# The layers' loop: TensorE's first feed-forward block goes between the transposes of q and k, ScalarE's row norm between the copies of q and k

## The chip, the core and the metric

The kernel runs on one core of a Trainium2 chip. The metric is the time of one execution on the device, in microseconds (us). TensorE (PE) does matmuls and transposes, VectorE (DVE) elementwise work and reductions, ScalarE (ACT) activations and copies, GpSimd (POOL) elementwise work, SyncE (SP) issues the transfers. Each engine works off its own list of instructions in order, and waits for another engine by a semaphore. SBUF is the memory that the engines work from, PSUM the one that TensorE writes to.

## What is computed

16 sequences of 512 rows and 256 channels go through an attention whose softmax runs over the queries, then a layer norm, then two layers (`DEPTH = 2`), and a last layer norm over the sum with the two layers' input. The change touches only the two layers. One layer:

```
h = shift_token(x)
q, k, v = split(h @ wqkv)                 # 8 heads of 64
q, k = l2norm(q) * qs, l2norm(k) * ksc    # then rotary tables
o = softmax(q k^T over this window of 128 rows and the one before) v
x = x + o @ wo
h = layernorm(shift_token(x)) * lg + lb
a, g = split(h @ w1 + b1)                 # 2 x 682
x = x + (a * gelu(g)) @ w2 + b2
```

## The kernel before

The first third of the span is the first attention; the function `layers` does the rest. It handles 2 x 16 sequences of 4 tiles of 128 rows: 128 tiles, numbered T = 4 n + w_, where n counts the sequences through both layers and w_ is the tile in its sequence. The order of work on each engine is written out by hand: each engine's function has a routine `one(n, ...)` with a loop over w_, whose calls stand in the order in which that engine executes them. Work of four ages is interleaved in one turn T: the attention of tile T, the end of the attention and the output projection of tile T-1, the layer norm of tile T-2, the projections to q, k and v of tile T+1, and the feed-forward of the sequence before (`feed`: three blocks a tile, `hidden(T, 0..2)`, 12 matmuls of 256 columns each, the last of every second tile 6, into `F0` or `F1`).

Numbers in float32 are multiplied as two parts, high and low: ScalarE copies the high part, VectorE subtracts it from the value and so gets the low part, and TensorE multiplies three pairs of parts.

The start of a turn, where the change lies:
- VectorE, at the end of turn T-1: the value of the last feed-forward block (`value`, L1352), then `scale_k` (L1322), which scales the rotated k by its norm; then `final_norm` (L1493, two instructions, only in turns w_=1 and w_=3 whose finished half belongs to the second layer, so just before turns w_=2 and w_=0); then the row statistics of tile T-2 (L1451 to L1457) and the output sum (L1464). GpSimd makes `rstd` of the statistics (L1127).
- VectorE, in turn T: `shift` from `rstd` (L1403), the inverse row sums (L1408), `low_qkT` for q and for k (both L1329), `value` of block 0, `low_hT` (L1364 to L1367), `oT` (L1419), and so on.
- TensorE, in turn T: transposes of q (L1639), of k (L1643, awaits `scale_k`), `hidden(T, 0)` (L1611), `times_v` of the second half of tile T-1 (L1583), `transpose_h` (x of tile T+1, L1520; the normed rows `hn` of tile T-2, L1524), `scores` of the first half (L1562, awaits both `low_qkT`), then the spread of the inverse sums (L1658, awaits ScalarE's copy `b_oU`, L1242), the projection to q (L1542), and so on. The block `hidden(T, 0)` uses `F0`, which the last block of turn T-1 used before it, and awaits that its value has been taken.
- ScalarE, in turn T: the copy of q (L1230), of k (L1232), `layernorm` (two instructions on L1165, await VectorE's `shift`), `gate` of block 0 (L1196), the copies of h^T (L1139 to L1143, await `transpose_h`), `oU` (L1242), `hnT` (L1156), and so on. In even turns ScalarE also does the gelu (L1258).

Of the kernel before, what the change touches and what calls it, by code (L numbers as in the profile page):

```python
# [16 lines left out]
TILES = SEQ // P  # L17
# [10 lines left out]
def need(engine, sem, value):  # L28

    if not (isinstance(value, int) and value <= 0):  # L30
        engine.wait_ge(sem, value)
# [725 lines left out]
def layers(nc, ctx, x_a, x_b, y_out, w, W, raw, wo, consts):  # L757
# [185 lines left out]
    def tile_exists(t):  # L943
        return not isinstance(t, int) or 0 <= t < ALL_TILES

    def seq_exists(n):
        return not isinstance(n, int) or 0 <= n < ALL_SEQS
# [185 lines left out]
    def _(act):  # L1133
# [26 lines left out]
        def layernorm(t, p, w2_, par2):  # L1160

            act.wait_ge(s_lsh, t + 1)
            need(act, s_hT, t + 3)
            for dst, src in ((hn[:, 0:P], x2[par2][:, w2_, 0:P]), (hn[:, P:CH], hs[:, w2_])):
                last = nc.scalar.activation(dst, src, ACT.Identity, bias=shift[p][:, 0:1], scale=rstd[p][:, 0:1])  # L1165
            last.then_inc(s_hn, 1)
# [56 lines left out]
        def one(n, par, r, layer):  # L1223
            for w_ in range(TILES):
                T = TILES * n + w_
                p = w_ % 2
                live, feed = tile_exists(T), seq_exists(n - 1)
                if live:
                    act.wait_ge(s_qkT, 2 * T + 1)
                    nc.scalar.activation(qT[:, HIGH], X[0][:].rearrange("p (b q) -> p b q", q=P), ACT.Copy).then_inc(s_qkTe, 1)  # L1230
                    act.wait_ge(s_qkT, 2 * T + 2)
                    nc.scalar.activation(kT[:, HIGH, :, p], X[1][:].rearrange("p (b q) -> p b q", q=P), ACT.Copy  # L1232
                                         ).then_inc(s_qkTe, 1)
                if tile_exists(T - 2):
                    layernorm(T - 2, p, (w_ - 2) % TILES, par if w_ >= 2 else 1 - par)
                if feed:
                    gate(T, 0, w_, layer)
                if tile_exists(T + 1) or tile_exists(T - 2):
                    evacuate_hT(T, w_)
                if tile_exists(T - 1):  # L1240
                    act.wait_ge(s_AV, T)
                    nc.scalar.activation(oU[:], M[:].rearrange("p (b q) -> p b q", q=P), ACT.Copy).then_inc(s_oU, 1)  # L1242
                if tile_exists(T - 2):
                    evacuate_hnT(T, n, w_, layer)
                if live:
                    exps(T, w_, 0)
                if tile_exists(T + 1):
                    squares(T + 1)
                if live:
                    act.wait_ge(s_PT, 2 * T + 1)  # L1250
                    evacuate_PT(w_, 0)
                if w_ % 2 == 0:
                    h, d = (1, 2) if w_ == 0 else (0, 1)
                    m = n - d
                    if seq_exists(m):

                        act.wait_ge(s_Fg, 3 * (TILES * m + 2 * h + 2))
                        nc.scalar.activation(g_sb[h][0:HC, 0:CHUNKS - 1], g_sb[h][0:HC, 0:CHUNKS - 1], ACT.Gelu)  # L1258
                        nc.scalar.activation(g_sb[h][0:LAST, CHUNKS - 1], g_sb[h][0:LAST, CHUNKS - 1], ACT.Gelu
                                             ).then_inc(s_ge, 1)  # L1260
                if feed:
                    gate(T, 1, w_, layer)
                if w_ % 2 == 0:
                    nc.scalar.preload_act_table_set("natural_log_exp_and_others")  # L1264
                if tile_exists(T + 1):
                    guess_norms(T + 1)
                if live:
                    exps(T, w_, 1)
                if tile_exists(T + 1):
                    evacuate_v(T + 1, (w_ + 1) % TILES)  # L1270
                if feed:
                    gate(T, 2, w_, layer)
                if live:
                    act.wait_ge(s_PT, 2 * T + 2)
                    evacuate_PT(w_, 1)
                if split_at(n, w_) is not None:
                    split_high(split_at(n, w_))
# [15 lines left out]
        def evacuate_PT(w_, hf):  # L1293
            nc.scalar.activation(PT[hf][:, :, keys(w_)], SB[:, :, keys(w_)], ACT.Copy).then_inc(s_PTe, 1)  # L1294
# [206 lines left out]
    def _(pe):  # L1501
# [127 lines left out]
        def one(n, par, r, layer):  # L1629
            for w_ in range(TILES):  # L1630
                T = TILES * n + w_
                live, feed = tile_exists(T), seq_exists(n - 1)

                counts["next"] = 16 * (r + 1 + par)
                tile_parity["next"] = (w_ + 1) % 2
                if live:
                    pe.wait_ge(s_qr, T + 1)
                    for b in range(PAIRS):
                        last = nc.tensor.transpose(X[0][:, b * P:(b + 1) * P], t1[0][:, 2 * b:2 * b + 2].rearrange("p h d -> p (h d)"), ident[:])  # L1639
                    last.then_inc(s_qkT, 1)  # L1640
                    pe.wait_ge(s_kr, T + 1)
                    for b in range(PAIRS):
                        last = nc.tensor.transpose(X[1][:, b * P:(b + 1) * P], t1[1][:, 2 * b:2 * b + 2].rearrange("p h d -> p (h d)"), ident[:])  # L1643
                    last.then_inc(s_qkT, 1)
                if feed:
                    hidden(T, 0, w_, layer)
                if tile_exists(T - 1):
                    n1, w1_ = back(n, w_, 1)
                    times_v(T - 1, w1_, 1)
                if tile_exists(T + 1) or tile_exists(T - 2):  # L1650
                    transpose_h(T, n, w_, par)
                if live:
                    scores(T, w_, 0)
                if tile_exists(T - 1):
                    pe.wait_ge(s_rw, T)
                    pe.wait_ge(s_oU, T)
                    for b in range(IH):
                        last = nc.tensor.transpose(M[:, b * P:(b + 1) * P], rwide[:, b * P:(b + 1) * P], ident[:])  # L1658
                    last.then_inc(s_R, 1)
                if tile_exists(T + 1):  # L1660
                    projection_ready(T + 1, layer(0 if w_ < 3 else 1))
                    project(0, s_q)
                if tile_exists(T - 1):
                    pe.wait_ge(s_oTn, T)
                    if T - 1 == TILES * SEQS:
                        pe.wait_ge(s_wo_loaded, 16)
                    for b in range(IH):
                        last = nc.tensor.matmul(M[:, 0:CH], oT[:, b], wo[:, b], start=(b == 0), stop=(b == IH - 1))  # L1668
                    last.then_inc(s_wo, 1)
                if tile_exists(T + 1):  # L1670
                    project(1, s_k)
                if live:
                    transpose_probs(T, w_, 0)
                if feed:
                    hidden(T, 1, w_, layer)
                if live:
                    scores(T, w_, 1)
                    need(pe, s_x2, T)
                    pe.wait_ge(s_ve, T + 1)
                    times_v(T, w_, 0)  # L1680
                if tile_exists(T + 1):
                    project(2, s_v)
                if feed:
                    hidden(T, 2, w_, layer)
                h, t, d, m = output_tile(n, w_)
                if seq_exists(m):
                    pe.wait_ge(s_ul[t], 2 * m + h + 1)
                    if (h, t) == (0, 0) and m % SEQS == 0:
                        pe.wait_ge(s_split, SPLITS.index(("w2", m // SEQS)) + 1)
                    if feed:  # L1690
                        pe.wait_ge(s_Fa, 3 * (T - TILES) + 2)
                    else:
                        pe.wait_ge(s_xo, T - 7)
                    for c in range(CHUNKS):
                        for a, b in PART_PAIRS:
                            last = nc.tensor.matmul(F[1][:, t], u_parts[:, a, c], w2[:, b, c],  # L1696
                                                    start=(c == 0 and (a, b) == PART_PAIRS[0]),
                                                    stop=(c == CHUNKS - 1 and (a, b) == PART_PAIRS[-1]))
                    last.then_inc(s_w2, 1)
                if live:  # L1700
                    transpose_probs(T, w_, 1)
# [83 lines left out]
```

## Time and profile before

| | |
|---|---|
| median of 3 runs | 4078.7 us (4073.8 to 4080.7) |
| the profiled execution | 4080.2 us, span 4078.3 us |
| TensorE matmul busy | 3877.4 us (95%) |
| TensorE weight load busy | 3289.1 us (81%) |
| VectorE busy | 3042.1 us (75%) |
| ScalarE busy | 2907.3 us (71%) |
| GpSimd busy | 2497.7 us (61%) |
| mean granted TensorE clock | 0.988 |

The span runs from the first to the last instruction; the execution's own time is 1.9 us more. The ends of matmuls are modelled and neighbouring groups overlap by some hundredths, so starts are the numbers to compare. In the timeline, a bracket gives the time that the engine sat idle before a row, and who released it.

### The profile page before, as it was taken

How to read it: one execution, taken by the hardware profiler on the slowest of the kernel's cores; microseconds unless marked ns; L12 is line 12 of the kernel's file. 1: busy time of each engine (PE TensorE's matmuls, PEld its weight loads, DVE VectorE, ACT ScalarE, POOL GpSimd, SP SyncE). 2: the span in 40 equal slices, each digit the busy share in tenths (PEclk: the TensorE clock that was granted, in tenths of full speed). 3: DMA queues.
4: the chain of work that ended last, by engine and by line, in shares of the span. 5: the costliest groups of instructions: out<-in, count | busy, mean ns of one | idle time of the engine just before them, and what ended most of it. 6: DMA issues, size and time to landing. Idle time of an engine off the chain costs nothing. (4 is left out here: it accounts for less than half of the span.)

```text
span 4078.3 us, 97966 instructions
## 1 busy us (share of the span) xinstructions
PE 3877.4 (95%) x36832; PEld 3289.1 (81%) x36832; DVE 3042.1 (75%) x7287; ACT 2907.3 (71%) x7341; POOL 2497.7 (61%) x2360
## 2 busy tenths in 40 slices
PE   6999999999999779999999999999999999999997
PEld 4777777777777668888888888888888888888886
DVE  4888888888888766666666666666777777777775
ACT  4767767677776567777777777777777777777774
POOL 4999999999999834444444444444444444444444
PEclk9999999999999999999999999999999999999998
DMA  7453444444454001000000000010000100010000
GB/s 111 70 72 66 68 72 72 71 66 71 70 75 61 29 31 33 15 17 15 23 15 17 23 15 18 15 42 23 20 25 20 30 20 25 20 31 23 23 25 26
DMA packets 179338, 159.38 MB, mean 39 GB/s; under 512 B 22322, under 2 KB 177844, under 8 KB 178868
## 3 DMA queue, kind: packets, MB, share of 16 engines
q1 hardware_dynamic: 177716, 152.60, 20.5%
q8 instruction: 293, 4.80, 0.5%
q14 instruction: 177, 1.45, 0.1%
q10 hardware_dynamic: 1152, 0.52, 0.1%
HBM read 52.40 MB, written 25.17 MB: 19 GB/s over the span
## 5 line engine op out<-in xcount | busy, mean ns | idle before, releaser
L384 ACT ACTIVATE a_p<-a_S 128x512 f32<-128x512 f32 x1024 | 528.8, 603 | 217.8 <-PE a_S L574 217.8
L280 POOL TENSOR_TENSOR a_z<-a_p 128x1024 f32<-128x1024 f32 x256 | 604.9, 2363 | 100.7 <-ACT a_p L384 96.1
L1542 PE MATMUL b_X<-b_wqkv,b_hT 128*128 128x512 f32 x2304 | 650.6, 418 | 1.3 <-DVE b_hT L1367 1.3
L1611 PE MATMUL b_F<-b_hnT,b_w 128*128 128x256 f32 (+1 forms) x4224 | 587.1, 287 | 7.8 <-issue 5.8
L1611 PEld LDWEIGHTS b_F<-b_hnT,b_w 128*128 128x128 f32 (+1 forms) x4224 | 535.5, 188 | 20.5 <-issue 8.4
L1288 ACT ACTIVATE b_p<-b_S,b_nb 128x256 f32<-128x256 f32 (+1 forms) x1024 | 444.2, 446 | 144.0 <-DVE b_nb L1340 139.3
L1542 PEld LDWEIGHTS b_X<-b_wqkv,b_hT 128*128 128x128 f32 x2304 | 417.9, 190 | 100.5 <-issue 21.8
L448 DVE TENSOR_TENSOR a_p<-a_p,a_O 128x1536 f32<-128x1536 f32 x256 | 446.5, 1744 | 4.2 <-ACT a_O L356 3.6
L433 DVE TENSOR_REDUCE a_low_max<-a_S 128x128 f32<-128x1024 f32 x256 | 313.0, 1222 | 161.0 <-PE a_S L564 160.9
L1340 DVE CUSTOM_DVE_ANT_0 b_S<-b_S,b_masks,b_rn 128x256 f32<-128x256 f32 (+1 forms) x1024 | 400.1, 452 | 1.2 <-PE b_S L1562 1.2
L1352 DVE TENSOR_SCALAR b_a<-b_F,w_b 128x256 f32<-128x256 f32 (+1 forms) x384 | 183.8, 479 | 283.2 <-ACT b_g L1196 279.2
L574 PE MATMUL a_S<-a_nm,c_identr 128*128 128x512 f32 x1024 | 325.3, 439 | 27.1 <-DVE a_nm L437 26.6
L1038 POOL TENSOR_TENSOR b_t<-b_t 128x512 f32<-128x512 f32 x128 | 166.0, 1297 | 298.6 <-DVE b_t L1312 298.6
L564 PE MATMUL a_S<-a_q,a_k 128*128 128x128 bf16 x4096 | 333.1, 221 | 12.8 <-DMA a_k<-a_parts 12.2
L283 POOL TENSOR_TENSOR a_z<-a_z 128x512 f32<-128x512 f32 x256 | 331.0, 1293 | 20.1
L1294 ACT ACTIVATE b_PT<-b_S 128x1024 f32<-128x1024 f32 (+1 forms) x256 | 235.2, 919 | 131.4 <-PE b_S L1572 131.4
L288 POOL TENSOR_TENSOR a_p<-a_p,a_zi 128x512 f32<-128x512 f32 x256 | 326.6, 1276 | 1.3 <-ACT a_zi L350 1.3
L606 PE MATMUL a_ZM<-a_z,c_ident 128*128 128x128 f32 x2048 | 324.7, 281 | 0.0
L1108 POOL TENSOR_TENSOR b_hnT<-b_hnT 128x256 fp32r<-128x256 f32 x128 | 93.5, 731 | 366.3 <-ACT b_hnT L1156 366.3
L433 DVE TENSOR_REDUCE a_ZM<-a_S 128x128 f32<-128x1024 f32 x256 | 312.9, 1222 | 0.0
L1127 POOL TENSOR_TENSOR b_rstd<-b_ve,c_half 128x1 f32<-128x1 f32 x128 | 70.0, 547 | 396.1 <-DVE b_ve L1457 396.1
L1696 PE MATMUL b_F<-b_w,b_u_parts 128*128 128x256 f32 x2304 | 298.8, 284 | 13.8 <-POOL b_u_parts L1075 11.7
(158 smaller groups left out, 9196.5 us busy)
## 6 DMA issues: line engine op xcount, KB each, us to landing
a_q<-a_parts SPq DMA_DIRECT2D x256, 128.0 KB, 5.0
a_k<-a_parts SPq DMA_DIRECT2D x248, 128.0 KB, 5.1
a_x<-in_x SPq DMA_DIRECT2D x16, 512.0 KB, 4.1
a_xr<-in_x SPq DMA_DIRECT2D x64, 128.0 KB, 5.1
x_after_heads<-a_n SPq DMA_DIRECT2D x64, 128.0 KB, 2.8
b_x<-x_after_heads SPq DMA_DIRECT2D x16, 512.0 KB, 3.9
x_after_layer<-b_xo SPq DMA_DIRECT2D x32, 256.0 KB, 2.5
b_x<-x_after_layer SPq DMA_DIRECT2D x16, 512.0 KB, 4.0
```

Source lines behind the costliest of these rows:

```text
L280: nc.gpsimd.tensor_tensor(z8[:], e[:, 0:8], e[:, 8:16], ALU.add).then_inc(s_zt, 1)
L283: nc.gpsimd.tensor_tensor(z4[u % 4][:], z8[:, 0:4], z8[:, 4:8], ALU.add).then_inc(s_zt, 1)
L288: nc.gpsimd.tensor_tensor(e, e, zinv[u % 2][:].unsqueeze(1).to_broadcast([P, HEADS - DVE_HEADS, P]), ALU.mult).then_inc(s_pp, 1)
L384: nc.scalar.activation(probs[u % NE][:, hs], S[:, hs], ACT.Exp, scale=HDIM ** -0.5).then_inc(s_exp, 1)
L433: nc.vector.tensor_reduce(out=(low_max[:], HIGH_MAX)[half], in_=S[:, 8 * half:8 * half + 8].rearrange("p h q -> p q h"), axis=AX.X, op=ALU ...
L448: nc.vector.tensor_tensor(e, e, ZI.unsqueeze(1).to_broadcast([P, DVE_HEADS, P]), ALU.mult).then_inc(s_p, 1)
L564: last = nc.tensor.matmul(S[:, h], k8[:, h % JH, h // JH, kt * P:(kt + 1) * P], q8[:, h % JH, h // JH, qt * P:(qt + 1) * P], start=(h % 4 ...
L574: nc.tensor.matmul(S[:, 4 * b:4 * b + 4], identr[:], negmax[u % 2][:].unsqueeze(1).to_broadcast([P, 4, P]), start=False, stop=True, skip_g ...
L1288: last = nc.scalar.activation(probs[hf][:, i, keys(w_)], SB[:, i, keys(w_)], ACT.Exp, bias=nb[hf][:, i:i + 1], scale=-1.0, accum_out=rs[w_ ...
L1340: last = nc.vector.tensor_tensor_reduce(out=SB[:, i, cols], in0=SB[:, i, cols], in1=hidden_keys, scale=rn[w_ % 2][:, h:h + 1], scalar=LARG ...
L1542: last = nc.tensor.matmul(X[i][:], hT_of(k, a), wqkv[:, b, k, i * INNER:(i + 1) * INNER], start=(k == 0 and (a, b) == PART_PAIRS[0]), stop ...
L1611: last = nc.tensor.matmul(F[i % 2][0:size, part], w1[:, a, k, col:col + size], hnT[:, b, k, hf * 2 * P:(hf + 1) * 2 * P], start=(k == 0 an ...
```

## The change

On TensorE, `hidden(T, 0)` moves from behind the transposes of k to ahead of them, so the wait for the scaled k (`s_kr`) stands behind the block. On ScalarE, `layernorm` moves from behind the copy of k to ahead of it, so the copy of k and the wait for its transposes stand behind the norm and its wait for VectorE's `shift`. No instruction is added or removed. The orders on VectorE, GpSimd and SyncE stay as they were.

```diff
--- before.py
+++ after.py
@@ -1228,11 +1228,12 @@
                 if live:
                     act.wait_ge(s_qkT, 2 * T + 1)
                     nc.scalar.activation(qT[:, HIGH], X[0][:].rearrange("p (b q) -> p b q", q=P), ACT.Copy).then_inc(s_qkTe, 1)
+                if tile_exists(T - 2):
+                    layernorm(T - 2, p, (w_ - 2) % TILES, par if w_ >= 2 else 1 - par)
+                if live:
                     act.wait_ge(s_qkT, 2 * T + 2)
                     nc.scalar.activation(kT[:, HIGH, :, p], X[1][:].rearrange("p (b q) -> p b q", q=P), ACT.Copy
                                          ).then_inc(s_qkTe, 1)
-                if tile_exists(T - 2):
-                    layernorm(T - 2, p, (w_ - 2) % TILES, par if w_ >= 2 else 1 - par)
                 if feed:
                     gate(T, 0, w_, layer)
                 if tile_exists(T + 1) or tile_exists(T - 2):
@@ -1638,12 +1639,13 @@
                     for b in range(PAIRS):
                         last = nc.tensor.transpose(X[0][:, b * P:(b + 1) * P], t1[0][:, 2 * b:2 * b + 2].rearrange("p h d -> p (h d)"), ident[:])
                     last.then_inc(s_qkT, 1)
+                if feed:
+                    hidden(T, 0, w_, layer)
+                if live:
                     pe.wait_ge(s_kr, T + 1)
                     for b in range(PAIRS):
                         last = nc.tensor.transpose(X[1][:, b * P:(b + 1) * P], t1[1][:, 2 * b:2 * b + 2].rearrange("p h d -> p (h d)"), ident[:])
                     last.then_inc(s_qkT, 1)
-                if feed:
-                    hidden(T, 0, w_, layer)
                 if tile_exists(T - 1):
                     n1, w1_ = back(n, w_, 1)
                     times_v(T - 1, w1_, 1)
```

TensorE, around the start of a turn in the steady part; names are program tiles: `b_t` the rotated q or k, `b_F` a feed-forward block, `b_S` the scores. Before:

```order
L1572 MATMUL b_S<-c_ident,b_p 128x128 x8
L1639 MATMUL b_X<-c_ident,b_t 128x128 x4
L1643 MATMUL b_X<-c_ident,b_t 128x128 x4
L1611 MATMUL b_F<-b_hnT,b_w 128x256 x12
L1583 MATMUL b_M<-b_PT,b_v 64x128 x8
L1520 MATMUL b_X<-c_ident,b_x 128x128 x2
L1524 MATMUL b_X<-c_ident,b_hn 128x128 x2
L1562 MATMUL b_S<-b_kT,b_qT 128x256 x12
L1658 MATMUL b_M<-c_ident,b_sq 128x128 x4
```

Now:

```order
L1573 MATMUL b_S<-c_ident,b_p 128x128 x8
L1640 MATMUL b_X<-c_ident,b_t 128x128 x4
L1612 MATMUL b_F<-b_hnT,b_w 128x256 x12
L1647 MATMUL b_X<-c_ident,b_t 128x128 x4
L1584 MATMUL b_M<-b_PT,b_v 64x128 x8
L1521 MATMUL b_X<-c_ident,b_x 128x128 x2
L1525 MATMUL b_X<-c_ident,b_hn 128x128 x2
L1563 MATMUL b_S<-b_kT,b_qT 128x256 x12
L1660 MATMUL b_M<-c_ident,b_sq 128x128 x4
```

The block of 12 (L1611, now L1612) stands between the two groups of four transposes instead of behind them; from `times_v` on all is in the same order. The next lines are shifted by a few.

ScalarE, at the start of a turn; `b_hn` is the normed row pair, `b_g` the gate. Before:

```order
L1294 ACTIVATE b_PT<-b_S 128x4x128
L1230 ACTIVATE b_qT<-b_X 128x512
L1232 ACTIVATE b_kT<-b_X 128x4x128
L1165 ACTIVATE b_hn<-b_x,b_shift,b_rstd 128x128
L1165 ACTIVATE b_hn<-b_hs,b_shift,b_rstd 128x128
L1196 ACTIVATE b_g<-b_F,w_b 128x256
L1139 ACTIVATE b_hT<-b_X 128x128
```

Now:

```order
L1295 ACTIVATE b_PT<-b_S 128x4x128
L1230 ACTIVATE b_qT<-b_X 128x512
L1165 ACTIVATE b_hn<-b_x,b_shift,b_rstd 128x128
L1165 ACTIVATE b_hn<-b_hs,b_shift,b_rstd 128x128
L1235 ACTIVATE b_kT<-b_X 128x4x128
L1196 ACTIVATE b_g<-b_F,w_b 128x256
L1139 ACTIVATE b_hT<-b_X 128x128
```

The copy of k (L1232, now L1235) stands behind the two instructions of the norm, and ahead of the gate.

## Rows read from the trace of the kernel before

**Rows 1.** List of waits, 1520 to 3960: who waits for whom, us, times, longest.

```profile
ACT b_hn L1165 <- DVE b_shift L1403: 54.9, 88, 2.6
...
PE b_M L1658 <- ACT b_oU L1242: 33.1, 119, 0.4
...
PE b_X L1643 <- DVE b_t L1322: 27.6, 87, 0.8
```

**Rows 2.** Busy time by window: engines, granted clock, DMA share, GB/s.

```profile
2000.00:2500.00 500.00, 488.37 (x3986) 431.86 (x3986) 346.81 (x1093) 378.56 (x1003) 230.99 (x289) 1.00 0.06 18
```

**Rows 3.** Timeline of TensorE, a tile w_=1: start, us, group, idle before.

```profile
2565.82 0.60 PE L1639 MATMUL b_X<-c_ident,b_t 128*128 128x128 f32 x4
2566.71 0.66 PE L1643 MATMUL b_X<-c_ident,b_t 128*128 128x128 f32 x4 [0.29 <-DVE b_t L1322]
2567.12 1.68 PE L1611 MATMUL b_F<-b_hnT,b_w 128*128 128x256 f32 x12
2568.73 0.66 PE L1583 MATMUL b_M<-b_PT,b_v 128*64 128x128 f32 x8
...
2569.90 0.99 PE L1562 MATMUL b_S<-b_kT,b_qT 64*128 64x256 f32 x12
2571.15 0.63 PE L1658 MATMUL b_M<-c_ident,b_sq 128*128 128x128 f32 x4 [0.26 <-ACT b_oU L1242]
```

**Rows 4.** Timeline of ScalarE, the same tile.

```profile
2567.40 0.60 ACT L1232 ACTIVATE b_kT<-b_X 128x512 fp32r<-128x512 f32 x1 [0.30 <-PE b_X L1643]
...
2568.80 0.48 ACT L1165 ACTIVATE b_hn<-b_hs,b_shift,b_rstd 128x128 f32<-128x128 f32 x1
2569.18 0.46 ACT L1196 ACTIVATE b_g<-b_F,w_b 128x256 f32<-128x256 f32 x1
2570.01 0.28 ACT L1139 ACTIVATE b_hT<-b_X 128x128 fp32r<-128x128 f32 x1 [0.37 <-PE b_X L1524]
```

**Rows 5.** Timeline of TensorE, even tile (w_=2), no final norm, next tile's start.

```profile
2505.89 0.60 PE L1639 MATMUL b_X<-c_ident,b_t 128*128 128x128 f32 x4
...
2511.16 0.63 PE L1658 MATMUL b_M<-c_ident,b_sq 128*128 128x128 f32 x4 [0.29 <-ACT b_oU L1242]
...
2526.40 0.38 PE L1639 MATMUL b_X<-c_ident,b_t 128*128 128x128 f32 x2
```

**Rows 6.** Timeline of ScalarE and VectorE, the same tile: copy, subtraction of q.

```profile
2507.01 0.59 ACT L1230 ACTIVATE b_qT<-b_X 128x512 fp32r<-128x512 f32 x1
...
2507.63 0.69 DVE L1329 TENSOR_TENSOR b_qT<-b_X,b_qT 128x512 fp32r<-128x512 f32 x1 [0.43 <-ACT b_qT L1230]
```

**Rows 7.** Timeline of TensorE, even tile (w_=2) with final norm, next tile's start.

```profile
3404.94 0.60 PE L1639 MATMUL b_X<-c_ident,b_t 128*128 128x128 f32 x4
3405.79 0.66 PE L1643 MATMUL b_X<-c_ident,b_t 128*128 128x128 f32 x4 [0.24 <-DVE b_t L1322]
...
3409.48 0.98 PE L1562 MATMUL b_S<-b_kT,b_qT 64*128 64x256 f32 x12
3410.69 0.63 PE L1658 MATMUL b_M<-c_ident,b_sq 128*128 128x128 f32 x4 [0.23 <-ACT b_oU L1242]
...
3418.06 0.98 PE L1562 MATMUL b_S<-b_kT,b_qT 64*128 64x256 f32 x12
3418.97 1.09 PE L1583 MATMUL b_M<-b_PT,b_v 128*64 128x128 f32 x16
...
3425.92 0.49 PE L1639 MATMUL b_X<-c_ident,b_t 128*128 128x128 f32 x3
```

**Rows 8.** Timeline of ScalarE and VectorE, the same tile.

```profile
3408.51 0.48 ACT L1165 ACTIVATE b_hn<-b_hs,b_shift,b_rstd 128x128 f32<-128x128 f32 x1
...
3408.66 0.68 DVE L1329 TENSOR_TENSOR b_kT<-b_X,b_kT 128x512 fp32r<-128x512 f32 x1
```

**Rows 9.** Timeline of ScalarE and TensorE, the tile w_=3 begun at 2526.40.

```profile
2529.46 0.48 ACT L1165 ACTIVATE b_hn<-b_hs,b_shift,b_rstd 128x128 f32<-128x128 f32 x1
...
2532.24 0.63 PE L1658 MATMUL b_M<-c_ident,b_sq 128*128 128x128 f32 x4 [0.27 <-ACT b_oU L1242]
```

## The prediction

> **What bounds the kernel now.** I read the busy time by window first. Between 2000 and 2500 us TensorE is busy 488.37 of 500 us at a granted clock of 1.00, while VectorE and ScalarE are busy 346.81 and 378.56 [rows 2]. So TensorE is the bound, and a tile costs what TensorE issues plus its few waits. The list of waits then names the waits of size on TensorE in the layers: 27.6 us before the k transposes for VectorE's scaling of k (L1322), and 33.1 us before the spread of the inverse sums (L1658) for ScalarE's copy `b_oU` [rows 1]. The rest is read from the timeline, tile by tile. I call the start of the q transposes (L1639) the tile's zero. Four kinds of tile matter: w_=1, w_=3, and the even ones (w_=0 and 2) without and with the final norm of the second layer, which VectorE does just before them.
>
> One point fixes all the costs: the start of L1658, which I call **R**. In an even tile without the final norm, R lies 5.27 us after zero and the next tile begins 15.24 after R [rows 5]. In an even tile with it, R lies 5.75 after zero and the next tile begins 15.23 after R [rows 7]. The 0.48 by which R is later is passed on whole to the period, since all that follows R is measured from it. So I need only how far R moves.
>
> R has two conditions: the scores (L1562) ahead of it on TensorE must be issued, and `b_oU` must be there. Now `b_oU` is last: TensorE waits 0.23 to 0.29 for it in each tile shown [rows 3, 5, 7, 9]. How long the scores take before the next instruction can start is read where nothing waits, at the second half's scores: 3418.06 to 3418.97, 0.91 us [rows 7].
>
> **What the change removes.** The first feed-forward block (12 matmuls, L1611) takes 1.61 us from its start to that of what follows (2567.12 to 2568.73) [rows 3], and now covers the wait for k: q transposes at 0, the block at about 0.41 (as it stood 0.41 behind the k transposes), the k transposes at 2.02. VectorE's scaled k was awaited at 0.89 in the w_=1 tile and at 0.85 in the even one with the final norm [rows 3, 7], so that wait goes. The block needs the last value block of the tile before; VectorE does that just ahead of the scaling of k, whose result released TensorE at 0.89, so at most a few hundredths of a wait are left. That, the move past the times-v block (L1583), the unchanged number of instructions, and the DMA queues and GpSimd, whose orders don't change, I cost at nothing: TensorE's own work is the same.
>
> **What is late next.** The scores need k split in two parts, and that runs over three engines: TensorE transposes k, ScalarE copies it (`b_kT`), VectorE subtracts for the low part (the second L1329), TensorE starts the scores. The steps, start to start:
> - k transposes to ScalarE's copy, where ScalarE waits for them: 2566.71 to 2567.40, 0.69 [rows 3, 4].
> - ScalarE's copy to VectorE's subtraction, where VectorE waits: 2507.01 to 2507.63, 0.62 [rows 6] (this is q's pair, same shapes).
> - subtraction of k to the scores: 3408.66 to 3409.48, 0.82 [rows 7, 8]. The scores seem to wait for it there, a little.
> - the scores to R: 0.91.
>
> ScalarE's queue is in order, and the change puts the two norm instructions (L1165) ahead of the copy of k. The norm waits for VectorE's shift of rows (54.9 us in all, 88 times of 121) [rows 1], which VectorE makes after scaling k, the statistics and the output sum. So the copy of k can start only where now the gate (L1196) starts: 0.38 after the second norm instruction (2568.80 to 2569.18) [rows 4]. Behind the blocked norm stand the copy of k, the gate, the copies of h^T and `b_oU`; VectorE's subtraction and TensorE's scores wait for the first of these.
>
> Kind by kind, with R as it would come out of this chain:
> - **w_=1** (31 tiles): the copy at 2569.18, the subtraction at 2569.80, the scores at 2570.62, R at 2571.53 where it was 2571.15 [rows 3, 4]: **+0.38**. The wait of 0.26 for `b_oU` is used up in this, and is part of why 0.72 later scores cost only 0.38.
> - **w_=3** (31 tiles): second norm instruction at 2529.46, the copy 2529.84, the subtraction 2530.46, the scores 2531.28, R 2532.19 against 2532.24 [rows 9]: **-0.05**. Here the longest removed wait and the new one cancel.
> - **even, with the final norm** (14 tiles of w_=2, 13 of w_=0): norm at 3408.51, the copy 3408.89, the subtraction 3409.51, the scores 3410.33, R 3411.24 against 3410.69 [rows 7, 8]: **+0.55**. I take the same for w_=0, whose scores are half as wide.
> - **even, without it** (37 tiles): there VectorE is early, and the copy waits for TensorE instead: k transposes at 2505.89 + 2.02 = 2507.91, the copy 2508.60, the subtraction 2509.22, the scores 2510.04, R possible at 2510.95, and `b_oU` still decides at 2511.16 [rows 5]: **0**, with 0.21 to spare.
>
> Sum: 27 x 0.55 + 31 x 0.38 - 31 x 0.05 = 14.9 + 11.8 - 1.6 = **+25.1 us**. The few tiles left (the first ones, with no feed-forward work yet, and the tail after the last live tile) I take as unchanged. The profiled execution took 4080.2 us (span 4078.3), 1.5 us above the median 4078.7: 4080.2 + 25.1 = 4105.3, so I say **4105**.
>
> **Bounds.** The least sure step is the one from the subtraction to the scores. Its floor is the subtraction's own 0.68 [rows 8], 0.14 less: 27 x 0.41 + 31 x 0.24 - 31 x 0.19 = +12.6, or 4093. For the ceiling, the copy of k starts only when the norm instruction ends (0.48 instead of 0.38 [rows 4]) and the scores cost their full 0.98 [rows 7], 0.17 more: 27 x 0.72 + 31 x 0.55 + 31 x 0.12 = +40.2, or 4120; the even tiles' spare 0.21 still covers that. I keep the middle, as each of its steps was seen with its receiver waiting.
>
> **Rivals.**
> *The wait is simply saved.* All 27.6 us of the wait for k [rows 1] come back and nothing new appears: 4080.2 - 27.6 = 4053, **faster**. It decides if the split of k is ready by the time that TensorE has done the times-v block and the transposes of x and the norm. Against it: even with ScalarE free, copy plus subtraction plus start are 2.13 behind the k transposes, and ScalarE isn't free. For it: only that I can't see the new order in this trace. The Trainium skill ("Perfetto Trace Analysis", section "Optimization Strategy") says to find the gaps of the most contended engine, find what releases them and make that start sooner; followed for this one gap, it gives the 4053 of this rival. The rows of the chain to R speak against it: the gap isn't closed but moved. Chance 0.06.
>
> *The new wait fits into the old one.* If the copy and subtraction of k pass quicker than I took, R is again set by `b_oU`. ScalarE would do the copy, the gate, the copies of h^T; from the first of those to R it is 1.14 (2570.01 to 2571.15) [rows 3, 4]. With 0.60 for the copy [rows 4] and 0.38 for the gate, w_=1 gives R 2569.18 + 0.98 + 1.14 = 2571.30 (+0.15), w_=3 gives 2531.96 (-0.28), the even ones with the final norm 3411.01 (+0.32): 27 x 0.32 + 31 x 0.15 - 31 x 0.28 = +4.6, or 4085. If the copy holds ScalarE for less, by 0.13 say, it is 89 x 0.13 = 11.6 less: 4073. The middle is 4079, **no change**. It needs the chain to be 0.23 to 0.24 shorter. Chance 0.12.
>
> *The even tiles lose too.* If the chain is longer by over 0.21 per tile, the 37 tiles now at zero join in and all 89 others grow: at 0.30 more it is 25.1 + 89 x 0.30 + 37 x 0.09 = +55, or 4135, **slower still**. Chance 0.05.
>
> *The block isn't moved in effect*, that is, it waits for the value block and the k transposes stay late: the order of instructions excludes the first, and a wait longer than 0.4 would be needed. I fold it into the others.
>
> **Numbers.** My case has 0.77 and lies between 4093 and 4120. About 0.2% is what a measurement of this kernel can tell from no change, here 8 us, so slower begins at 4087. Slower is my case and the longer chain, 0.77 + 0.05 = 0.82. The case of no change gives 0.12 to "same", the saved wait 0.06 to "faster". The range reaches from 4086 to 4122: it takes in my bounds and a little for the scatter between runs.
>
> **What would show it.** In the changed kernel's waits, TensorE's wait for the scaled k should be gone, and a wait before L1563 (the scores) for VectorE's low part of k should stand in its place, of some 0.6 to 0.9 us in w_=1 and in the even tiles with the final norm. The wait of R for `b_oU` should stay only in the even tiles without the final norm. The tile periods should be longer by 0.38, -0.05, 0.55 and 0. VectorE should wait for ScalarE's copy of k in each tile, and ScalarE's copy should start right behind the norm in all but the 37 even tiles. I am wrong if w_=3 gains several tenths (the chain is shorter than I read), if the copy of k doesn't hold the scores, or if the period doesn't follow R.

## The result, and the profile after the change

The changed kernel takes 4116.9 us (median of 4 runs, 4115.9 to 4118.3) where the kernel before takes 4079.7 in the same comparison: ratio 1.0094, 95% interval 1.0077 to 1.0112. It is slower, and inside the range, 12 us above the predicted 4105. The span of its profiled execution is 4113.9 us against 4078.3, 35.6 more.

The list of waits of the changed kernel, 1520 to 3990 us (who waits for whom, us, times, longest), against [rows 1]:

```profile
ACT b_hn L1165 <- DVE b_shift L1404: 112.0, 87, 3.1
...
DVE b_kT L1330 <- ACT b_kT L1235: 91.2, 120, 3.5
...
PE b_S L1563 <- DVE b_kT L1330: 71.8, 86, 0.9
...
PE b_X L1525 <- ACT b_hn L1165: 14.4, 29, 4.5
...
PE b_M L1660 <- ACT b_oU L1243: 11.0, 34, 0.4
```

TensorE's wait for the scaled k, 27.6 us, is gone from the list. In its place stand 71.8 us before the scores (L1563), for VectorE's low part of k, in 86 turns, and 14.4 before the transposes of the normed rows. The wait for `b_oU` fell from 33.1 to 11.0 us: it is left in 34 turns. ScalarE's wait for the shift grew from 54.9 to 112.0, and that time now lies ahead of the copy of k, for which VectorE waits 91.2 us.

The same 500 us of the first layer as [rows 2]:

```profile
2000.00:2500.00 500.00, 484.79 (x3958) 429.11 (x3957) 342.66 (x1085) 375.85 (x1002) 229.05 (x287) 1.00 0.06 17
```

TensorE is busy 3.6 us less in 500, at the same granted clock. Turn by turn it reads so. A turn w_=1 (compare [rows 3, 4]), first TensorE:

```profile
2573.11 0.60 PE L1640 MATMUL b_X<-c_ident,b_t 128*128 128x128 f32 x4
2573.46 1.68 PE L1612 MATMUL b_F<-b_hnT,b_w 128*128 128x256 f32 x12
2574.98 0.60 PE L1647 MATMUL b_X<-c_ident,b_t 128*128 128x128 f32 x4
2575.51 0.66 PE L1584 MATMUL b_M<-b_PT,b_v 128*64 128x128 f32 x8
...
2576.62 0.44 PE L1525 MATMUL b_X<-c_ident,b_hn 128*128 128x128 f32 x2
2577.92 0.98 PE L1563 MATMUL b_S<-b_kT,b_qT 64*128 64x256 f32 x12 [0.86 <-DVE b_kT L1330]
2578.83 0.66 PE L1660 MATMUL b_M<-c_ident,b_sq 128*128 128x128 f32 x4
```

ScalarE and then VectorE in the same turn:

```profile
2575.69 0.49 ACT L1165 ACTIVATE b_hn<-b_x,b_shift,b_rstd 128x128 f32<-128x128 f32 x1 [1.30 <-DVE b_shift L1404]
2576.09 0.48 ACT L1165 ACTIVATE b_hn<-b_hs,b_shift,b_rstd 128x128 f32<-128x128 f32 x1
2576.47 0.57 ACT L1235 ACTIVATE b_kT<-b_X 128x512 fp32r<-128x512 f32 x1
```

```profile
2575.44 0.21 DVE L1404 TENSOR_SCALAR b_shift<-b_mv,b_rstd 128x1 f32<-128x1 f32 x1 [0.33 <-POOL b_rstd L1127]
...
2577.08 0.69 DVE L1330 TENSOR_TENSOR b_kT<-b_X,b_kT 128x512 fp32r<-128x512 f32 x1 [0.76 <-ACT b_kT L1235]
```

VectorE's shift starts at 2575.44, the norm's second instruction at 2576.09, the copy of k 0.38 behind it, the subtraction 0.61 behind that, the scores 0.84 behind that, R (now L1660) 0.91 behind that. R is 5.72 after the turn's zero, where it was 5.33. The k transposes, begun at 2574.98 and over 0.60 later, had been done for 0.9 us when ScalarE got to the copy.

An even turn without the final norm, and the w_=3 turn that follows it (compare [rows 5, 9]):

```profile
2513.15 0.60 PE L1640 MATMUL b_X<-c_ident,b_t 128*128 128x128 f32 x4
...
2518.42 0.63 PE L1660 MATMUL b_M<-c_ident,b_sq 128*128 128x128 f32 x4 [0.29 <-ACT b_oU L1243]
...
2533.66 0.60 PE L1640 MATMUL b_X<-c_ident,b_t 128*128 128x128 f32 x4
...
2538.57 0.99 PE L1563 MATMUL b_S<-b_kT,b_qT 64*128 64x256 f32 x12 [0.79 <-DVE b_kT L1330]
2539.49 0.65 PE L1660 MATMUL b_M<-c_ident,b_sq 128*128 128x128 f32 x4
...
2554.05 0.60 PE L1640 MATMUL b_X<-c_ident,b_t 128*128 128x128 f32 x4
```

In the even turn R is at 5.27, held by `b_oU`, as before. In w_=3 it is at 5.83, held by the scores' wait of 0.79, where it was at 5.84. An even turn with the final norm (compare [rows 7]):

```profile
3263.69 0.60 PE L1640 MATMUL b_X<-c_ident,b_t 128*128 128x128 f32 x4
...
3269.10 0.98 PE L1563 MATMUL b_S<-b_kT,b_qT 64*128 64x256 f32 x12 [0.86 <-DVE b_kT L1330]
3270.02 0.66 PE L1660 MATMUL b_M<-c_ident,b_sq 128*128 128x128 f32 x4
...
3285.28 0.60 PE L1640 MATMUL b_X<-c_ident,b_t 128*128 128x128 f32 x4
```

R is at 6.33 instead of 5.75, the period 21.59 instead of 20.98. The differences of all turn periods between the two profiled executions, matched turn by turn, give the whole:

| turns | number | per turn | sum, us |
|---|---|---|---|
| w_=1 | 30 | +0.40 | +12.1 |
| w_=3 | 27 | +0.01 | +0.3 |
| even with final norm, w_=2 | 14 | +0.60 | +8.4 |
| even with final norm, w_=0 | 13 | +0.53 | +6.9 |
| three of these 13: extra, at half clock | 3 | +1.6 | +4.9 |
| even without final norm | 32 | 0.00 | -0.3 |
| turns behind a split of weights (T = 63, 68, 71) | 3 | | +3.1 |
| first turns (T = 3 to 7, and the start of T = 3) | | | +2.6 |
| tail behind the start of turn 127 | | | -2.4 |
| span | | | 35.6 |

The line of the half clock is in no term of the prediction. Two stretches at half clock and one at full, then the scores of the turn that the second line lies in, and the projection behind them:

```profile
2981.00:2985.00 4.00, 4.00 (x22) 3.47 (x21) 2.04 (x10) 3.50 (x13) 2.18 (x2) 1.00 0.01 2
3229.00:3231.00 2.00, 2.00 (x6) 1.60 (x5) 1.65 (x9) 1.28 (x7) 1.50 (x2) 0.50 0.00 0
3972.00:3976.00 4.00, 4.00 (x15) 3.31 (x14) 1.83 (x9) 3.33 (x13) 2.46 (x2) 0.57 0.01 4
```

```profile
3227.12 0.90 PE L1563 MATMUL b_S<-b_kT,b_qT 64*128 64x128 f32 x12 [0.86 <-DVE b_kT L1330]
...
3228.43 2.91 PE L1543 MATMUL b_X<-b_wqkv,b_hT 128*128 128x512 f32 x6
```

The columns are the stretch, its length, busy time of TensorE, its weight loads, VectorE, ScalarE and GpSimd, then the granted clock. In a turn at full clock, the six matmuls of 512 columns behind R last 1.65 us; here, with the clock at 0.50 (1.2 instead of 2.4 GHz), 2.91. TensorE had waited 0.28 us before the transposes of the normed rows and 0.86 before the scores in the turn before the clock fell. This is T = 88, 104 and 124; in the other w_=0 turns of that kind the same waits left the clock at 1.00. T = 71, behind a split of weights, had such a fall too, which is in its row; the kernel before had none there:

```profile
2875.16 0.44 PE L1525 MATMUL b_X<-c_ident,b_hn 128*128 128x128 f32 x2 [1.58 <-ACT b_hn L1165]
2876.46 1.46 PE L1563 MATMUL b_S<-b_kT,b_qT 64*128 64x256 f32 x12 [0.86 <-DVE b_kT L1330]
2877.85 1.11 PE L1660 MATMUL b_M<-c_ident,b_sq 128*128 128x128 f32 x4
```

These scores take 1.39 us to R instead of 0.91, and from R to the next zero (2893.45) it is 15.60 where the kernel before has 14.52 (2866.95 to 2881.47). So about 1.6 of the 2.15 us by which T = 71 is longer are the clock.

### The profile page after: what moved, and what is told of

Same layout as the page of the kernel before. It is cut to its first block and busy times, and to the rows that moved or that the text cites. A ratio compares the mean times of both kernels' runs of the same rounds, so it can differ in the third digit from the quotient of the medians.

```text
span 4113.9 us, 97906 instructions
## 1 busy us (share of the span) xinstructions
PE 3865.4 (94%) x36772; PEld 3292.4 (80%) x36832; DVE 3033.3 (74%) x7287; ACT 2894.6 (70%) x7341; POOL 2498.3 (61%) x2360
## 5 line engine op out<-in xcount | busy, mean ns | idle before, releaser
L1612 PE MATMUL b_F<-b_hnT,b_w 128*128 128x256 f32 (+1 forms) x4224 | 584.7, 287 | 6.8 <-issue 6.2
L1612 PEld LDWEIGHTS b_F<-b_hnT,b_w 128*128 128x128 f32 (+1 forms) x4224 | 532.1, 187 | 20.6 <-issue 7.4
L1563 PE MATMUL b_S<-b_kT,b_qT 64*128 64x256 f32 (+1 forms) x3072 | 248.4, 293 | 81.6 <-DVE b_kT L1330 77.6
```

The costliest lines, as they stand in the source:

```text
L1612: last = nc.tensor.matmul(F[i % 2][0:size, part], w1[:, a, k, col:col + size], hnT[:, b, k, hf * 2 * P:(hf + 1) * 2 * P], start=(k == 0 an ...
```

## The experiments

Times are medians; each run stands beside runs of the kernel before on the same chip, which took 4075 to 4080 us.

**Theory and rivals.** The theory is that of the prediction: R starts at the later of two ends, the scores, which hang on ScalarE's copy of k, and `b_oU`; and the change loses since ScalarE's norm waits for VectorE's shift ahead of that copy. The first rival: the block's new place costs the time, by putting the k transposes 1.4 us later. The second: the wait for `b_oU` or for k each stand in for something else that ends at the same time, so that no single edit helps.

**1. One half of the change at a time.** TensorE's half alone, that is, only this of the diff:

```diff
+                if feed:
+                    hidden(T, 0, w_, layer)
+                if live:
                     pe.wait_ge(s_kr, T + 1)
...
-                if feed:
-                    hidden(T, 0, w_, layer)
```

> Only TensorE's half of the change: the feed-forward block ahead of the k transposes, ScalarE in the old order (copy of k, then the norm). Theory (R, the start of the spread of the inverse sums, is set by the later of the scores and ScalarE's copy b_oU, and each engine's order delays what stands behind): the copy of k waits for later transposes and starts 2.7 us after the turn's zero, the norm behind it at 3.2 where it was 2.1 to 2.6, so the transposes of the normed rows and with them h^T and b_oU come later: R +0.37 in w_=1, -0.13 in w_=3, about 0 in even tiles with the final norm, +0.44 in the other even ones. Sum 31*0.37 - 31*0.13 + 37*0.44 = +24 us, 4104. Rival (the whole loss comes from ScalarE's move, the block alone only hides the wait for k): 0 to -28 us, 4052 to 4080.

4091.8 us, ratio 1.0032 (1.0021 to 1.0043): slower by 12, half of what the theory gave; the rival's gain is excluded. By kinds of turn: w_=1 +0.21, w_=3 -0.25, even with the final norm 0.00, the other even ones +0.27. The signs are the theory's; three of the four came out 0.12 to 0.17 lower. An even turn without final norm, TensorE and then ScalarE:

```profile
2512.03 0.60 PE L1639 MATMUL b_X<-c_ident,b_t 128*128 128x128 f32 x4
...
2513.88 0.60 PE L1646 MATMUL b_X<-c_ident,b_t 128*128 128x128 f32 x4
...
2517.57 0.63 PE L1659 MATMUL b_M<-c_ident,b_sq 128*128 128x128 f32 x4 [0.29 <-ACT b_oU L1242]
```

```profile
2514.52 0.60 ACT L1232 ACTIVATE b_kT<-b_X 128x512 fp32r<-128x512 f32 x1 [0.78 <-PE b_X L1646]
2515.01 0.48 ACT L1165 ACTIVATE b_hn<-b_x,b_shift,b_rstd 128x128 f32<-128x128 f32 x1
2515.40 0.48 ACT L1165 ACTIVATE b_hn<-b_hs,b_shift,b_rstd 128x128 f32<-128x128 f32 x1
```

The k transposes start 1.85 after zero, not at 2.02: I had taken 0.41 and 1.61 from the old places of q's step and the block, and in the new order they take 0.35 and 1.50; the whole chain is earlier by that 0.17. ScalarE waits for them (0.78), and the norm stands behind, starting at 2.98; R moves to 5.54.

ScalarE's half alone:

```diff
+                if tile_exists(T - 2):
+                    layernorm(T - 2, p, (w_ - 2) % TILES, par if w_ >= 2 else 1 - par)
+                if live:
                     act.wait_ge(s_qkT, 2 * T + 2)
...
-                if tile_exists(T - 2):
-                    layernorm(T - 2, p, (w_ - 2) % TILES, par if w_ >= 2 else 1 - par)
```

> Only ScalarE's half of the change: the norm ahead of the copy of k, TensorE in the old order. Theory: the copy of k is held by the norm's wait for VectorE's shift exactly as in the full change, so w_=1 +0.40, w_=3 about 0, even tiles with the final norm +0.55 to 0.60, other even tiles 0: 12 + 0 + 15.5 = +28 us, 4108, and TensorE waits twice in a turn, for the scaled k and for k's low part. Rival (the block's place causes the loss, by pushing the k transposes 1.4 us back): at most a few us, 4080 to 4085.

4113.6 us, ratio 1.0084 (1.0069 to 1.0099). Turn by turn its periods are those of the full change: w_=1 +0.40, w_=3 +0.02, even with the final norm +0.60 and +0.54, the others 0.00. A turn w_=1:

```profile
2573.08 0.60 PE L1640 MATMUL b_X<-c_ident,b_t 128*128 128x128 f32 x4
2573.97 0.66 PE L1644 MATMUL b_X<-c_ident,b_t 128*128 128x128 f32 x4 [0.29 <-DVE b_t L1323]
...
2577.89 0.99 PE L1563 MATMUL b_S<-b_kT,b_qT 64*128 64x256 f32 x12 [0.66 <-DVE b_kT L1330]
```

Both waits stand in it, 0.29 for the scaled k and 0.66 before the scores, and the scores start at 4.81, exactly where they start in the full change. So the block move, added to ScalarE's, hides 0.29 us and gives back nothing: TensorE waits 0.86 in one place instead. ScalarE's move alone makes the loss of the steady turns. The halves don't add up, 12 and 34 us alone and 37 together, as R follows the later of two ends. With its waits parted, none of this kernel's turns with a final norm ran at half clock, which is 4.9 us less than in the full change's profile; the medians differ by 3.3.

**2. Take away the wait for the shift.** If the shift holds the norm and the norm the copy, an earlier shift must bring R back. First the final norm behind the statistics, on top of the full change:

```diff
-                if finished(n, w_, layer):
-                    final_norm(*finished(n, w_, layer))
                 if tile_exists(T - 1):
...
                     nc.vector.tensor_scalar(ve[q][:, 0:1], mv[q][:, 1:2], EPS, None, ALU.add).then_inc(s_st, 1)
+                if finished(n, w_, layer):
+                    final_norm(*finished(n, w_, layer))
```

> The full change, with VectorE doing the final norm (two instructions, 0.65 us) behind the row statistics instead of ahead of them, so that shift comes 0.65 earlier in the even tiles with a final norm. Theory (VectorE's shift holds ScalarE's norm, which holds the copy of k): in these 27 tiles R falls from 6.33 to about 5.68, the tile becomes as short as before the change or shorter by 0.07; other kinds keep their cost. 4117 - 27*0.64 = 4100, and the three turns at half clock go with the shorter waits, 5 us more: 4095. Rival (the copy of k is late because of its transposes, not because of shift): no change against the full change, 4117.

4103.7 us, ratio 1.0059 (1.0044 to 1.0074), 13 below the full change; 22 were expected, five of them from the half clock. R fell from 6.33 to 5.91 in w_=2, 0.42 instead of 0.64. VectorE in such a turn that begins at 3258.66:

```profile
3260.21 0.73 DVE L1494 TENSOR_SCALAR b_x<-b_xo,b_fmv,b_frstd 128x256 f32<-128x256 f32 x2
3260.85 0.42 DVE L1465 TENSOR_TENSOR b_xo<-b_F,b_x 128x256 f32<-128x256 f32 x1
3261.18 0.21 DVE L1404 TENSOR_SCALAR b_shift<-b_mv,b_rstd 128x1 f32<-128x1 f32 x1
```

The shift starts at 2.52 instead of 2.93, 0.41 earlier and not 0.65. The expectation had overlooked that the final norm, though behind the statistics now, still stands ahead of the output sum and the shift; it can only fill the 0.30 that VectorE had waited for `b_rstd`. R follows the shift by 0.42 for 0.41. No w_=0 turn was at half clock.

Then an edit that moves the shift in all turns: VectorE scales k ahead of the last value block, whose gate it waits for anyway.

```diff
-                if feed:
-                    value(T, 2, w_, layer)
                 if tile_exists(T + 1):
                     scale_k(T + 1, 1 - p)
+                if feed:
+                    value(T, 2, w_, layer)
```

The kernel before with it, and the full change with it:

> The kernel before, with VectorE scaling k ahead of the last value block, while it waits for that block's gate anyway. Theory (the wait for the scaled k and the late shift of rows are both VectorE's order): the wait of TensorE for k goes, and all up to b_oU comes earlier by as much: -0.45 us in w_=1, -0.55 in w_=3, -0.42 in even tiles with the final norm, 0 in the others: 31*0.45 + 31*0.55 + 27*0.42 = -42 us, 4037. Rival (the wait for k only stands in for the one for b_oU, which ends at the same time whatever k does): within 10 us of 4080.

> The full change with the same edit on VectorE, so that k's scaling and the shift come 0.6 us earlier. Theory (the change loses because ScalarE's norm waits for the shift ahead of the copy of k): R -0.2 in w_=1, -0.65 in w_=3, 0 in even tiles with the final norm, 0 in the others, against the kernel before: -28 us, 4052, that is 65 us below the change itself; and above the kernel with the edit alone (4037), as there is no wait for k left for the block to cover. Rival (the change loses by the place of the block or of the copy, not by the wait for the shift): it keeps its loss of 37 us over the kernel with the edit alone, 4074.

4031.8 us, ratio 0.9898 (0.9883 to 0.9913), and 4064.4 us, 0.9969 (0.9958 to 0.9981). On the kernel before the edit gives w_=1 -0.53, w_=3 -0.58, even with the final norm -0.48, the others 0.00. On the change it gives, against the kernel before, -0.21, -0.53, between -0.04 and +0.02, and 0.00, where -0.2, -0.65, 0 and 0 were expected. The sum, 4064, lies between theory (4052) and rival (4074), and doesn't tell them apart; the kinds of turn do, as the shift moved each by about the amount worked out from it. But over the kernel with the edit alone the change still loses 33 us. The wait is shorter, not gone:

```profile
PE b_S L1563 <- DVE b_kT L1330: 42.6, 86, 0.9
```

I had put that difference at 15 us. By kinds of turn, what the change costs over the edit alone is +0.31 in w_=1, +0.05 in w_=3 and about +0.48 with the final norm, 24 us in all; the rest lies in the first turns, behind the splits of weights and in the tail, with 2.2 us in T = 71, which fell to half clock here and not in the kernel with the edit alone. Both sides were off: w_=3 gained less with the change than worked out, and on the kernel before each kind gained 0.03 to 0.08 more.

**3. Is R held by `b_oU` in the kernel before?** ScalarE's copy `b_oU` ahead of its copies of h^T:

```diff
-                if tile_exists(T + 1) or tile_exists(T - 2):
-                    evacuate_hT(T, w_)
                 if tile_exists(T - 1):
                     act.wait_ge(s_AV, T)
                     nc.scalar.activation(oU[:], M[:].rearrange("p (b q) -> p b q", q=P), ACT.Copy).then_inc(s_oU, 1)
+                if tile_exists(T + 1) or tile_exists(T - 2):
+                    evacuate_hT(T, w_)
```

> The kernel before, with ScalarE's copy b_oU moved ahead of its copies of h^T. Theory (in the kernel before R waits for b_oU in nearly all turns, 0.23 to 0.36 us each, and the period follows R): R is set by the scores, 0.92 behind their start, and the projection behind it by VectorE's low part of h^T: -0.33 us in w_=3 and in even tiles without final norm, -0.24 in w_=1, -0.06 in even tiles with the final norm: 37*0.33 + 31*0.33 + 31*0.24 + 27*0.06 = -31 us, 4049. Rival (the wait for b_oU only stands in for another that ends at the same time, the low part of h^T for the projection): within 5 us of 4080.

> The full change, with ScalarE's copy b_oU moved ahead of its copies of h^T. Theory (R is the later of scores and b_oU; after the change only the even tiles without final norm are still held by b_oU): only those 37 gain, 0.35 each, the others stay held by the scores: 4117 - 13 = 4104, where the same edit gave the kernel before 31 us. The three turns at half clock may stay or go, 5 us. Rival (the edit is worth the same whatever holds the scores): 4117 - 31 = 4086.

On the kernel before: 4048.6 us, ratio 0.9928 (0.9912 to 0.9945), 31 us gained as worked out: w_=1 -0.33, w_=3 -0.31, even ones -0.35 and -0.31, with the final norm +0.01. Of TensorE's two waits the one for `b_oU` is gone and this one is left:

```profile
PE b_X L1643 <- DVE b_t L1322: 31.7, 87, 0.8
```

On the full change: 4100.2 us, ratio 1.0066 (1.0051 to 1.0081), 17 us less than the change. Each against its own runs of the kernel before, it is 25 us slower where the change is 37, so 12 less where 13 were expected. Only the even turns without final norm gain (-0.36 and -0.35); w_=1, w_=3 and those with the final norm stay at +0.39, +0.02, +0.60 and +0.55. The same edit is worth 0.31 to 0.35 where `b_oU` holds R, and nothing where the scores hold it. That is what "the later of two" means, and it rules out the second rival.

**4. Both edits, and the three.** 

> The kernel before with both edits: b_oU ahead of the copies of h^T on ScalarE, the scaling of k ahead of the last value block on VectorE. Theory: they take away different waits and add up: 4049 - 31*0.45 - 31*0.55 - 27*0.7 = 3999. Rival: they cover the same time and the sum is no better than the better one, 4037.

4006.6 us, ratio 0.9832 (0.9818 to 0.9847). w_=1 gains 0.85 and w_=3 0.90, the sums of the single edits (0.33 + 0.53 and 0.31 + 0.58). It is 8 us above the 3999 expected, in part because the even turns with the final norm gained 0.55 to 0.57 and not 0.7. TensorE's list of waits from 1520 to 3900 us has now only these six waits, and none that comes back each turn:

```profile
PE b_X L1524 <- ACT b_hn L1165: 7.8, 3, 4.5
...
PE b_F L1611 <- issue: 5.8, 1, 5.8
...
PE b_S L1572 <- ACT b_p L1288: 2.1, 2, 1.9
```

> The kernel of both edits (b_oU ahead of the copies of h^T, the scaling of k ahead of the last value block) and the final norm behind the row statistics. Theory: in the 27 even tiles with the final norm the late shift still delays ScalarE's norm, gate and b_oU, 0.22 to 0.29 a tile against the same tile without a final norm; with the edit they become equal: 4007 - 27*0.25 = 4000. Rival (TensorE has no wait left there that the shift could end): 4007.

3996.1 us, ratio 0.9797 (0.9781 to 0.9813): **2.0% faster than the kernel before**, the lowest time of these runs. The even turns with a final norm are now as short as those without (18.74 and 20.20 in both). Its stretch from 2000 to 2500 us:

```profile
2000.00:2500.00 500.00, 500.00 (x4120) 446.04 (x4118) 375.60 (x1121) 388.96 (x1031) 238.06 (x298) 1.00 0.06 19
```

By the profile TensorE is busy in all of it, so what is left to win there is TensorE's own work.

**5. The half clock.** The changed kernel once more, with nothing altered.

> The changed kernel once more, to see its turns at half clock. In its first profile TensorE's granted clock fell to 0.5 for 3.4 us in three of the 13 even tiles w_=0 with a final norm, behind two waits of 0.28 and 0.86 us, and each of these turns took 1.6 us more. If the fall depends on how the turns lie against something that does not start with the kernel, other turns or another number of them fall this time, and the span moves by 1.6 us for each; if it belongs to these turns, the same three do.

4117.4 us. This time T = 100 and 124 ran at half clock, 1.6 us more each, and T = 88 and 104 didn't. The span was 1.5 us longer all the same (4115.4 against 4113.9): the tail behind turn 127 took 4.0 us more than in the first execution. The stretch behind the scores of T = 100:

```profile
3474.00:3476.00 2.00, 2.00 (x14) 1.63 (x13) 1.19 (x6) 1.50 (x4) 0.19 (x1) 0.72 0.00 0
3476.00:3478.00 2.00, 2.00 (x6) 1.60 (x5) 0.79 (x6) 1.72 (x9) 2.00 (x2) 0.50 0.00 0
```

So among the w_=0 turns the fall does not belong to certain ones. In the kernels that have the norm ahead of the copy of k it goes like this: the full change had 3 and 2 such w_=0 turns, the change with `b_oU` first 2, and the three in which the waits were shorter or parted (ScalarE's half alone, final norm late, scaling first) none. Few turns, so a pattern and no proof. And the fall is not peculiar to those waits: T = 71 had one of 3.4 us in both executions of the change, in ScalarE's half alone, in the change with `b_oU` first or with the scaling first, and also in the two kernels of experiment 4, which have the norm behind the copy of k; there it stood behind one wait of 1.62 us for the normed rows. Behind the same wait of 1.62 us the clock stayed at 1.00 in the kernel before with the scaling first alone, so the same wait went with both.

## Why the prediction was right, and where it was short

**The frame held.** In the steady turns at full clock the period follows R one to one, R is the later of scores and `b_oU`, and ScalarE's norm holds the copy of k: each is shown, by the matched turns and by experiments 1 to 3.

**The kinds of turn.** w_=1: +0.38 predicted, +0.40 measured. w_=3: -0.05, +0.01. Even with the final norm: +0.55, and +0.60 or +0.53. The others: 0, 0.00. The chain's steps were 0.38, 0.61, 0.84, 0.91 where 0.38, 0.62, 0.82, 0.91 were used. Together these turns gave 27.4 us of the predicted 25.1. The bound of 0.68 for the step to the scores was not needed.

**What was moved but didn't count.** The k transposes came at 1.85 and not at 2.02. In the full change this costs nothing, as the copy of k waits for the norm; in TensorE's half alone it was the mis-sized term, 24 expected and 12 measured. From zero to the times-v block it is 2.4 us in either order (2.40 in the change, 2573.11 to 2575.51; 2.39 before, in the turn of [rows 5], where nothing waits); only k's transposes lie earlier within it.

**The terms that were missing.** Of the 12 us between forecast and result, 2.3 are in the kinds above. The rest: the three turns at half clock, 4.9 us. I had read the granted clock of 1.00 with waits of 0.3 us and had taken it for given, though the change was to make waits of three times that. Then the first turns, 2.6 us, which I had set to zero as "the few tiles left", and the turns in which weights are split, 3.1, which I had counted among the others of their kind: there too the norm waits for VectorE, which has just split weights, and the copy of k behind it. But that is not all of it. About 1.6 of the 3.1 are the half clock of T = 71, which makes 6.5 us of half clock in all; and of the first turns' 2.6 a part is clock too, as from 1480 to 1505 us the mean granted clock is 0.80 where the kernel before has 0.86. How much the waits cost there is not parted from it. The tail gave 2.4 back, but only in this execution: in the second one of the changed kernel it was 1.6 longer than in the kernel before, and T = 63 and 68, here +0.7 and +0.3, came out at -0.4 and +1.3. Outside the steady turns, then, one execution does not fix what the change costs. The last 1.6 us are between the difference of the spans (35.6) and that of the medians (37.2).

**The rivals.** The saved wait (4053) failed for the reason given: the gap moved to the scores. "The new wait fits into the old one" (4079) came true in no kind of turn: it gave +0.15, -0.28 and +0.32 with R held by `b_oU`, and R was held by the scores in all three. That w_=3 stays as it was is the removed wait and the new one cancelling, as forecast. The longer chain (4135) did not occur; the even turns kept their spare time.

Part of the close number is luck: the 2.4 of the tail offset half of the 4.9 at half clock, and neither was foreseen. Not settled: what, in the turns T = 88, 104 and 124, let the clock fall and not in their ten likes. The second execution shows only that it changes from one to the next.

## What to carry to other kernels

In these runs a wait on the busiest engine was worth only the distance to the next condition of the same stretch: write down, for the instruction from which the period is measured, all its conditions and their times, before moving one. In an engine that works in order, what is put ahead must not wait for something later than what it is put ahead of: here a copy of 0.6 us, whose transposes were done, was held for 0.9 us in the w_=1 turn shown, by two instructions that waited for VectorE. The gains lay in the other direction, in moving work that is ready (the scaling of k, the copy `b_oU`) ahead of work that waits, for 2.0% without an instruction more or less.

## What the runs showed of the hardware

TensorE's granted clock fell to half behind short waits, in a stretch in which it otherwise is never idle: behind 0.28 and 0.86 us in one turn of 20 us it fell in some executions of that turn (T = 88 in the first) and not in others (T = 88 in the second), and each fall lasted 3.4 us in the records and cost 1.6 us. The Trainium skill ("TensorE: Matmul & The Clock Gate", section "A second HAM failure mode: psum-queue depth-cycling") describes a kernel whose clock moves between the two levels because of frequent short idles between groups of matmuls; the trace agrees with its direction, though here most such idles (10 of 13) had no effect.

A group's time from start to start depends on its neighbour: the 12 matmuls of the feed-forward block took 1.61 us ahead of the times-v block (2567.12 to 2568.73, kernel before) and 1.52 ahead of the k transposes (2573.46 to 2574.98), and the k transposes 0.41 ahead of the feed-forward block and 0.53 ahead of the times-v block (2574.98 to 2575.51). The sum of the stretch stayed at 2.4 us, but a chain that starts from within it moved by 0.15.
